# A vision transformer block on eight cores: VectorE's copies and biases moved to other engines, the relative-position sums in another bank, zero products in TensorE's order

### Which function is being tuned?

```python
h = tok(x, W, b, pos_embed)                       # (64, 36, 192), with cls_tok: 37 tokens
h = h + attn(layernorm(h))                        # 8 heads of 96; logits q.k / sqrt(96) + bias(rel_emb)
# second layer, on n = layernorm(h) * g1 + b1:
scores = sigmoid(n @ Wr + br)
idx = top_k(-scores, 6)                           # the routed tokens of each image
q, k, v = n @ Wq + bq, n @ Wk + bk, n @ Wv + bv   # 12 heads of 16
attn_out = softmax(q @ k.T / 4) @ v @ Wo + bo
pooled = sum(scores / (sum(scores) + 1e-6) * n)
mix_out = (n + scores * pooled) @ Wm + bm
h = h + n' + where(routed, attn_out, mix_out)     # n' = layernorm(h) without gain
out = h + gelu((layernorm(h) * g2 + b2) @ W1 + bf1) @ W2 + bf2
```

### Which lines change?

- Of the six copies of a fourth head's rows by VectorE, four become DMA moves from a ScalarE copy that now takes all 128 rows; two stay.
- VectorE no longer writes the last 64 columns of each normalised tile a second time: ScalarE copies them. The bias of the second attention's queries, keys, values and of the mix comes as a 112th row of the products; ScalarE copies the values and the turned keys. The remainders of the second and third set of weights, the epsilon additions of two layer norms and the share of each score go to GpSimd.
- The sums of the relative positions are taken and turned earlier, and the repeating product writes bank 0 in place of 6. The bias is laid out in two halves by heads in place of three parts by images.
- The order of calls changes on every engine, and so does the order of loads: the second set of weights is loaded once the moves are issued, the output projection behind it. Nine calls, with fifteen zero products of 128x128 by 128 columns in all, are put into TensorE's order.

```diff
-        TOK_BANK, N1_BANK = (0, 1, 2), (3, 4, 5)
+        TOK_BANK, N1_BANK = (0, 1, 2), (3, 4, 4)
         V_PAIR, QK_PAIR = (3, 0, 1), (2, 3, 0, 1, 2, 3)
         REL_BANK, REL_AT = 5, 400
-        REP_BANK = 6
+        REP_BANK = 0
         SCORE_BANK = (0, 1, 3, 0, 1, 0)
...
+            def move_last_head(c):
+                q, n = divmod(c, QCH)
+                sp.wait_ge(qk_copied, c + 1)
+                sp.dma_start(qk[n * TAIL:(n + 1) * TAIL, q * QUAD + QCH], qk_all_heads[D1:, q * QUAD + n]).then_inc(qk_moved[q], 16)
...
             sp.wait_ge(rel_copied, 1)
             sp.dma_start(a["bias_sums"], rel_row[:]).then_inc(sums_written, 16)
-            sp.dma_start(w_o[:], a["w_o"]).then_inc(ld_wo, 16)
             sp.wait_ge(sums_written, 16)
             sp.wait_ge(windows_zeroed, 2)
             row = a["bias_sums"]
             row = bass.AP(tensor=row.tensor, offset=row.offset, ap=[[1, TOKP], [RELW, H1], [1, TOK]])
             sp.dma_start(windows[0:TOKP].rearrange("p (h k) -> p h k", h=H1), row).then_inc(windows_read, 16)
-            sp.dma_start(rows[:, 0:FIRST_ROWS], a["rows"][:, 0:FIRST_ROWS]).then_inc(ld_rows, 16)
+            move_last_head(0)
+            move_last_head(1)
             sp.dma_start(vecs[:], a["vecs"]).then_inc(ld_vecs, 16)
+            move_last_head(3)
+            move_last_head(4)
             sp.wait_ge(qk_lo_ready, 1)
             sp.wait_ge(qk_hl_ready, 1)
             sp.dma_start(w_b0[:], a["w_b0"]).then_inc(ld_wb, 16)
-            sp.dma_start(w_b1[:], a["w_b1"]).then_inc(ld_wb, 16)
-            sp.dma_start(rows[:, FIRST_ROWS:], a["rows"][:, FIRST_ROWS:]).then_inc(ld_more_rows, 16)
-            sp.dma_start(k2_t[EH:], a["mask_k"]).then_inc(ld_masks, 16)
-            sp.dma_start(q2_heads[EH:], a["mask_q"]).then_inc(ld_masks, 16)
-            sp.dma_start(w_o2[0:EH], a["w_o2"][0:EH]).then_inc(ld_wo2, 16)
-            sp.dma_start(w_o2[EH:], a["w_o2"][EH:]).then_inc(ld_wo2, 16)
-            sp.wait_ge(vm_padded, 1)
-            sp.dma_start(vm2[GT:MIXP, :, E:], a["bm"]).then_inc(ld_bm, 16)
+            sp.dma_start(w_b1[0:E1], a["w_b1"]).then_inc(ld_wb, 16)
+            sp.dma_start(w_b1[E1:], a["w_b1"]).then_inc(ld_wb, 16)
+            sp.dma_start(w_o[:], a["w_o"]).then_inc(ld_wo, 16)
+            sp.dma_start(rows[:, 0:FIRST_ROWS], a["rows"][:, 0:FIRST_ROWS]).then_inc(ld_rows, 16)
...
+                pool.wait_ge(mv1_done, g + 1)
+                pool.tensor_scalar(ve1[0:n, g:g + 1], mv1[0:n, g, 1:2], EPS, None, ALU.add).then_inc(ve1_done, 1)
...
-            def lay_bias(j):
+            def lay_bias(q):
                 pool.wait_ge(rep_copied, 1)
-                if j == 0:
-                    pool.wait_ge(ld_const, 16)
-                at = slice(j * TOK, (j + 1) * TOK)
-                pool.tensor_tensor(bias[:, :, at], bias_rep[:], cst("apart", GT)[:, at].unsqueeze(1).broadcast_to([GT, H1, TOK]),
+                pool.wait_ge(ld_const, 16)
+                wide = [GT, QUAD, IMAGES[0], TOK]
+                pool.tensor_tensor(bias[:, heads(q)].rearrange("p h (j k) -> p h j k", j=IMAGES[0]), bias_rep[:, heads(q)].unsqueeze(2).broadcast_to(wide),
+                                   cst("apart", GT).rearrange("p (j k) -> p j k", j=IMAGES[0]).unsqueeze(1).broadcast_to(wide),
                                    ALU.add).then_inc(bias_ready, 1)
...
+                pool.wait_ge(wb_lo_ready, 1)
+                pool.wait_ge(wb_hl_hi, 1)
+                pool.tensor_tensor(w_b_hl[E1:], w_b1[E1:], w_b_hl[E1:].bitcast(F32), ALU.subtract).then_inc(wb_hl_ready, 1)
+                pool.wait_ge(wb_hl_ready, 1)
...
+            def share_of_scores(g):
+                n = ROWS[g]
+                pool.wait_ge(mine_done, g + 1)
+                pool.tensor_scalar(total_e[0:n, g:g + 1], total[0:n, g:g + 1], 1e-6, None, ALU.add).then_inc(total_e_done, 1)
...
+            def repeat_n1(g):
+                n = ROWS[g]
+                act.wait_ge(n1_ready, g + 1)
+                act.copy(n1[0:n, g, E:], n1[0:n, g, E0:E]).then_inc(n1_twice, 1)
...
-                act.copy(qk[:, c // QCH * QUAD + c % QCH], pair[QK_PAIR[c]][0:D1, :, 0:LIVE]).then_inc(qk_copied_act, 1)
+                p = D1 if c % QCH == QCH - 1 else 128
+                act.copy(qk_all_heads[0:p, c // QCH * QUAD + c % QCH], pair[QK_PAIR[c]][0:p, :, 0:LIVE]).then_inc(qk_copied, 1)
...
+            def copy_vm2(g):
+                n = ROWS[g]
+                act.wait_ge(vm2_done, g + 1)
+                act.wait_ge(bias2_padded, BIAS2_PADS)
+                act.copy(vm2[0:n, g], bank(VM_BANK, n, 0, 2 * E)).then_inc(vm2_copied, 1)
+
+            def copy_k2t(g):
+                n = ROWS[g]
+                act.wait_ge(k2_turned, g + 1)
+                act.copy(k2_t[0:EH, g, :, 0:n], y_bank(g, EH, 0, 2 * n).rearrange("p (k t) -> p k t", k=2)).then_inc(k2t_ready, 1)
...
-                for lo, hi, at in ((0, E, 0), (E0, E, E)):
-                    dve.tensor_scalar(n1[0:n, g, at:at + hi - lo], bank(TOK_BANK[g], n, lo, hi - lo), mv1[0:n, g, 0:1], rstd1[0:n, g:g + 1],
-                                      ALU.subtract, ALU.mult).then_inc(n1_ready, 1)
+                dve.tensor_scalar(n1[0:n, g, 0:E], bank(TOK_BANK[g], n, 0, E), mv1[0:n, g, 0:1], rstd1[0:n, g:g + 1],
+                                  ALU.subtract, ALU.mult).then_inc(n1_ready, 1)
...
-            def split_w_b():
-                dve.wait_ge(wb_hl_hi, 1)
-                dve.tensor_tensor(w_b_hl[E1:], w_b1[:], w_b_hl[0:E1].bitcast(F32), ALU.subtract).then_inc(wb_hl_ready, 1)
-
-            def split_w_f():
-                dve.wait_ge(wf_hl_hi, 1)
-                dve.tensor_tensor(w_f_hl[E1:], w_f1[:], w_f_hl[0:E1].bitcast(F32), ALU.subtract).then_inc(wf_hl_ready, 1)
...
-            def copy_qk(c):
+            def copy_last_head(q):
+                c = q * QCH + QCH - 1
                 dve.wait_ge(qk_done, c + 1)
-                n = c % QCH
-                dve.tensor_copy(qk[n * TAIL:(n + 1) * TAIL, c // QCH * QUAD + QCH],
-                                pair[QK_PAIR[c]][D1:128, :, 0:LIVE]).then_inc(qk_copied_dve, 1)
+                dve.tensor_copy(qk[D1 - TAIL:D1, q * QUAD + QCH], pair[QK_PAIR[c]][D1:128, :, 0:LIVE]).then_inc(last_head_copied, 1)
...
-            def copy_vm2(g):
-                n = ROWS[g]
-                dve.wait_ge(vm2_done, g + 1)
-                if g == 0:
-                    dve.wait_ge(ld_more_rows, 16)
-                    dve.wait_ge(vm_padded, 1)
-                dve.tensor_tensor(vm2[0:n, g], bank(VM_BANK, n, 0, 2 * E), bv_none[0:n], ALU.add).then_inc(vm2_copied, 1)
-
-            def bias_k2(g):
-                n = ROWS[g]
-                dve.wait_ge(k2_turned, g + 1)
-                dve.tensor_tensor(k2_t[0:EH, g, :, 0:n], y_bank(g, EH, 0, 2 * n).rearrange("p (k t) -> p k t", k=2),
-                                  bk.unsqueeze(2).broadcast_to([EH, 2, n]), ALU.add).then_inc(k2t_ready, 1)
 
             def q2_by_head(g):
                 s = SLOTS[g]
                 dve.wait_ge(gather_done, g + 1)
-                dve.tensor_tensor(q2[:, g, :, 0:s], x_bank(g, EH, GATHER_AT, 2 * s).rearrange("p (k s) -> p k s", k=2),
-                                  bq.unsqueeze(2).broadcast_to([EH, 2, s]), ALU.add).then_inc(q2_ready, 1)
-                dve.wait_ge(q2_ready, g + 1)
                 wide = [EH, 2, HC, s]
-                dve.tensor_tensor(q2_heads[0:EH, g, :, 0:HC * s].rearrange("p k (h s) -> p k h s", h=HC), q2[:, g, :, 0:s].unsqueeze(2).broadcast_to(wide),
+                dve.tensor_tensor(q2_heads[0:EH, g, :, 0:HC * s].rearrange("p k (h s) -> p k h s", h=HC),
+                                  x_bank(g, EH, GATHER_AT, 2 * s).rearrange("p (k s) -> p k s", k=2).unsqueeze(2).broadcast_to(wide),
                                   cst("headq", EH).unsqueeze(1).unsqueeze(3).broadcast_to(wide), ALU.mult).then_inc(q2h_ready, 1)
...
             def keep_warm(n):
-                zeros(n, pair[IDLE_BANK // 2][:, IDLE_BANK % 2])
+                pe.wait_ge(qk_copied, 4)
+                zeros(n, bank(WO_BANK, 128, 0, 512))
...
+            def keep_warm_late(n):
+                pe.wait_ge(h2_ready, G)
+                zeros(n, bank(WO_BANK, 128, 0, 512))
...
             def turn_rel():
                 pe.wait_ge(rel_summed, 1)
-                pe.wait_ge(n1_lo_ready, G)
+                pe.wait_ge(ld_ident, 16)
                 pe.transpose(bank(REL_BANK, H1, REL_AT, REL), rel_sums[:], ident[0:REL, 0:REL]).then_inc(rel_turned, 1)
 
             def repeat_bias():
                 pe.wait_ge(windows_read, 16)
                 pe.wait_ge(ld_const, 16)
-                pe.wait_ge(qk_copied_act, 2)
-                pe.wait_ge(qk_copied_dve, 2)
+                pe.wait_ge(v_copied_act, 2)
+                pe.wait_ge(v_copied_dve, 2)
                 pe.matmul(bank(REP_BANK, GT, 0, H1 * TOK), cst("flip", WIN), windows[:], start=True, stop=True).then_inc(rep_done, 1)
...
```

(163 more changed lines are left out.)

320 lines of the change are left out of this document (173 added, 147 removed).

### What did one profiled run look like?

How to read it: one execution, slowest core, us unless ns; L and a number is a source line. 1 busy time by engine, 2 the same in 40 slices (tenths; PEclk the granted TensorE clock), 3 DMA queues, 4 the chain that set the end, 5 groups by cost and what they waited for, 6 DMA issues and landing times.

```text
span 101.7 us, 1659 instructions; the slowest of 8 cores (98.3 to 101.7 us)
## 1 busy us (share of the span) xinstructions
PE 83.7 (82%) x539; PEld 73.8 (73%) x539; DVE 61.6 (61%) x183; ACT 40.6 (40%) x130; POOL 38.8 (38%) x63
## 2 busy tenths in 40 slices
PE   5955994699699958689997899599984589999980
PEld 5843983588598947588895888399862459999960
DVE  0002279933896795799878997895987970612110
ACT  0500056129544494976522230173424165533220
POOL 7300152306904908773953910202602981600000
PEclk9999999759999999999999999966999855799998
DMA  2989999202999990000000000000000000001100
GB/s 30 309 176 263 247 230 221 65 0 35 261 220 264 249 251 20 0 3 6 0 0 0 0 0 6 0 0 0 3 0 3 0 0 6 0 0 34 34 0 22
DMA packets 4284, 7.53 MB, mean 74 GB/s; under 512 B 1090, under 2 KB 2590, under 8 KB 4276
## 3 DMA queue, kind: packets, MB, share of 16 engines
q1 hardware_dynamic: 3748, 6.68, 27.3%
q10 hardware_dynamic: 528, 0.75, 3.1%
HBM read 7.20 MB, written 0.23 MB: 73 GB/s over the span
## 4 chain that ended last, share of the span: by engine, by line
PE 42%; DVE 23%; DMA 10%; POOL 8%; issue 7%; ACT 4%; SPq 2%; DVEq 0%; POOLq 0%
DMA w_v<-in_w_v 10%; PE pair L1341 6%; PE pair L1184 4%; POOL w_qk_lo L375 4%; PE pair L1172 3%; DVE w_v_hl L726 3%; DVE logits L764 2%; POOL bias L382 2%; DVE negmax L767 2%; DVE probs_t L779 2%; PE pair L1297 2%; DVE n L923 2%; PE pair L1323 2%; PE pair L1324 2%; PE pair L1282 2%
## 5 line engine op out<-in xcount | busy, mean ns | idle before, releaser
L554 ACT ACTIVATE logits<-logits,negmax 111x111 f32<-111x111 f32 (+1 forms) x24 | 8.7, 368 | 2.7 <-DVE negmax L767 2.7
L1060 PE MATMUL pair<-w_tok,x_t 128*111 128x192 f32 (+1 forms) x36 | 7.2, 349 | 2.6 <-DMA x_t<-in_x_t 2.5
L1184 PE MATMUL pair<-w_o,ctx_t 96*111 96x192 f32 (+1 forms) x48 | 8.7, 328 | 0.1
L1060 PEld LDWEIGHTS pair<-w_tok,x_t 128*111 128x111 f32 (+1 forms) x36 | 5.9, 179 | 3.7 <-DMA x_t<-in_x_t 2.0
L1184 PEld LDWEIGHTS pair<-w_o,ctx_t 96*111 96x111 f32 (+1 forms) x48 | 7.3, 165 | 0.6 <-ACT ctx_t L560 0.4
L390 POOL TENSOR_TENSOR probs<-logits,den_inv 111x444 f32<-111x444 f32 (+1 forms) x6 | 5.1, 844 | 6.8 <-DVE den_inv L772 6.8
L616 ACT ACTIVATE x_t<-pair,vecs 128x222 f32<-128x222 f32 (+1 forms) x12 | 4.6, 385 | 6.7 <-PE pair L1326 6.4
L705 DVE BATCH_NORM_STATS2 stats<-pair 111x6 f32<-111x192 f32 (+1 forms) x3 | 1.1, 361 | 9.6 <-PE pair L1064 9.6
L1341 PE MATMUL pair<-w_ff,x_t 128*111 128x192 f32 (+1 forms) x36 | 6.8, 331 | 0.0
L1172 PE MATMUL pair<-probs_t,v 111*96 111x111 f32 (+1 forms) x48 | 5.6, 258 | 1.3 <-DVE probs_t L779 1.3
L1172 PEld LDWEIGHTS pair<-probs_t,v 111*96 111x96 f32 (+1 forms) x48 | 4.9, 163 | 2.2 <-issue 1.2
(11 more groups left out here) (186 smaller groups left out, 263.6 us busy)
## 6 DMA issues: line engine op xcount, KB each, us to landing
w_qk<-in_w_qk SPq DMA_DIRECT2D x2, 384.0 KB, 8.8
w_tok<-in_w_tok ACTq DMA_DIRECT2D x2, 288.0 KB, 4.6
w_o<-in_w_o SPq DMA_DIRECT2D x1, 576.0 KB, 5.1
w_ff<-in_w_ff SPq DMA_DIRECT2D x1, 576.0 KB, 8.3
rows<-in_rows SPq DMA_DIRECT2D x1, 420.0 KB, 8.3
w_v<-in_w_v SPq DMA_DIRECT2D x2, 192.0 KB, 7.9
w_qk<-in_w_qk SPq DMA_DIRECT2D x2, 192.0 KB, 10.6
w_qk<-in_w_b SPq DMA_DIRECT2D x1, 384.0 KB, 4.8
```

Of the source, the lines that this page charges most:

```text
L554: act.activation(exp1[0:n, u, i * n:(i + 1) * n], logits[0:n, u, i * n:(i + 1) * n], ACT.Exp, bias=negmax[0:n, u, i:i + 1], accum_out=den1 ...
L1060: pe.matmul(out, x_of(g, c), w_tok[:, c], start=(c == 0), stop=False)
L1184: mm = pe.matmul(bank(WO_BANK, n, 0, E), ctx1_t[:, hd, cols(g)], w_o[:, hd], start=(hd == 0), stop=(hd == H1 - 1))
```

### How long did it take before?

| what | value |
|---|---|
| time, median of 3 runs | 102.6 us (102.33 to 103.62) |
| time of the profiled execution | 103.44 us |
| span of the profiled execution, slowest core | 101.7 us (others from 98.3 us) |
| mean granted TensorE clock, slowest core | 0.930 |
| busy PE / DVE / ACT / POOL | 83.7 / 61.6 / 40.6 / 38.8 us |
| shares of the chain that ended last | PE 42%, DVE 23%, DMA 10%, POOL 8%, issue 7%, ACT 4% |
| windows of the bias, from DMA issue to landing | 4.7 us |

### What was predicted before the run?

Between 32 and 82 us VectorE and TensorE were taken to pace the kernel in turn. From 102.6 us, 102.6 - 1.2 - 2.3 - 2.5 - 1.6 + 1.0 = 96.0 us, range 92.5 to 100.2 us.

### Faster or slower?

New time over old: 1.029, so slower.

The kernel became slower: 105.91 us, median of four runs (104.99 to 107.84), against 102.47 us (102.12 to 103.62) before; ratio 1.029, 95% interval 1.016 to 1.041. Times in this document are medians of all executions, while ratios and intervals leave out those that ran slow, with one die over 1% longer at a lower clock or more than 1.5% above the fastest of their kernel. The profiled execution of the changed kernel took 107.84 us, the longest of the four.

What follows compares the result with a forecast made beforehand.

Steps and rivals of the forecast that it cites:

- 1.0 us against the gain: Whole kernel: 1.0 us added for later ScalarE copies, remainders now on GpSimd and fifteen zero products of over 0.1 us each.
- the other side: First scores wait for fourth-head DMA moves, softmax 3 us later; loads reach projections late: 105 us; slower by over 2%, 0.05.
- The rest of VectorE's relief: Behind the second term: fewer VectorE copies, second halves of normalised tiles, bias additions and single-column operations; credited 2.5 us.
- the clock at 1.6 us: From 80 to 86 us: zero products fill TensorE's idle gap behind the last layer norm, where clock was 0.55; 1.6 us.
- the bias term: Before first softmax: earlier-turned relative-position row, sooner-free bank and half the bias sufficing bring the bias's end about 1.2 us forward.
- second term: On the chain: fourth-head copy (0.79 us), weight remainder (1.20 us) and some 0.3 us of another copy leave VectorE; 2.3 us.

### Why was the prediction wrong?

The forecast was 96.0 us, and faster with a chance of 0.87. The changed kernel takes 105.91 us, 3.4 us more than the kernel before (ratio 1.029, 1.016 to 1.041).

**The main cause of the outcome** is two placements that the sum did not contain, and that together cost more than the rest of the change brings: a load of weights that comes late, and GpSimd's subtractions that lie over instructions of VectorE. With the load of the output projection's weights put ahead of the moves of the fourth head, and GpSimd's subtractions for the feed-forward weights held back until VectorE had done the second group's normalisation, and nothing else altered, the kernel took 100.37 us, ratio 0.976 to the kernel before (0.971 to 0.981). The load alone brought the ratio from 1.029 to 1.005, the held-back subtractions from there to 0.976. The split is rougher than the sum, since the 1.005 rests on two of ten executions: by the medians of all the load brought 1.5 us and the held-back subtractions 4.5 us. Either way the overlap is the larger part, and it is on every core: from the first group's gain to the second feed-forward layer the eight cores took 35.5 to 36.8 us with it and 31.9 to 32.0 us without.

**The step that failed most: moving work to GpSimd was given no cost to VectorE.** The forecast put 1.0 us against the gain for all the moved and added work together, as if an engine off the chain took nothing from its neighbours. That is also less than its own parts: fifteen zero products of over 0.1 us each are 1.5 us by themselves. In the changed kernel GpSimd's two subtractions of 1.8 us lay over two VectorE instructions that read both of their large tensors from SBUF. Those took 2.18 and 1.77 us; with the subtractions held back they took 0.42 us each. TensorE waited 2.7 us for them on all eight cores, against 0.5 us, and its granted clock then fell from 1.00 to 0.50, the lower of its two levels: on one core of the kernel with only the load moved, the next projection took 2.84 us, and 1.52 us with both placements mended. The Trainium skill, SBUF — State Buffer, section Summary: rules for kernel authors, says that where a VectorE instruction has two SBUF inputs and the GpSimd operation beside it reads SBUF, the second one to issue is blocked in full until the first has finished. The trace agrees on who is held and for how long: each gain instruction ended 0.2 us after a subtraction, and with the subtractions held back to where they met instructions with one operand in PSUM, those kept their 0.33 us. The recorded starts agree for the second of the two and not for the first, which begins 0.16 us ahead of the subtraction. The kernel before ran one of these subtractions from 48.99 to 50.80 us, but beside instructions with one tensor in PSUM or only one in SBUF, which kept their 0.36 to 0.46 us; in the changed kernel the subtractions lie over the gain. They did so too with the output projection's load on time, so that load did not put them there; whether the new order or the other loads did was not tried.

**The late loads were seen, but as the other side.** The strongest way to a slower kernel was named as moves that hold the softmax back by 3 us and loads that come late to the projections, 105 us. That this number is near the measured one is luck. Its second half happened, its first did not: the four moves of the slowest core landed in 2.0 us (median), not 4.7, and in no core did TensorE wait for one; and the larger cost, the overlap, was not in it. The load of the output projection was issued at 35.0 us in place of 23.4 and took 9.6 us in place of 5.1, behind 768 KB of other weights. The slowest core waited 2.5 us for it and then ran some twelve microseconds at a clock of 0.50; between the first logits and the first gain it took 23.9 us where a core that did not wait took 17.3. With that load ahead of the second set of weights instead, but still behind the moves, the kernel took 108.55 us, since GpSimd then waited 4.6 us for the second set: the queue behind the moves was too long for either order of it.

**Term by term.** The bias was to be ready 1.2 us earlier, and the softmax with it. The bias was in fact laid out 2.5 us earlier, at 30.5 us against 32.9, but the first logits came at 33.7 us against 33.0 (medians of eight cores each), and at 33.5 to 35.0 us in the six edited kernels: TensorE's order has five chunks of queries and keys ahead of the first scores, before it was four, and it stopped 0.6 us for the copy of the bias. This term has the wrong sign. (The row of the relative positions is turned three value products earlier, not two.) The copies of the fourth head and the weight remainder off the chain were to bring 2.3 us; from the first logits to the first gain the kernel took 18.7 us and takes 17.3 us where the load is on time, so 1.4 us. The rest of VectorE's relief was put at 2.5 us, out of about 11 us of removed work where VectorE's busy time fell by 8.5, and the clock at 1.6 us. Together they were sized well once the overlap is gone: from the first gain to the second feed-forward layer 36.2 us before (median of eight cores), 31.9 us with both placements mended, 36.3 us in the changed kernel. The low clock of the kernel before from 80 to 86 us followed 2.0 us of waiting for GpSimd's normalising in the second attention, not a layer norm. The zero products do keep the clock: without them it is 0.50 to 0.65 from 80 to 84 us and the typical core about 2 us slower, though the time of the slowest core showed no difference (100.90 against 100.37 us).

Even with both placements mended the kernel stands at 100.4 and not at 96 us. By the stages above, 1.9 us of this are the wrong sign of the bias term and 0.9 us the smaller second term; that is an estimate, from medians of cores. In the profiled execution of the mended kernel the slowest core also began its logits at 36.3 us, 2.2 us later than the slowest core of before; what decides which core opens late was not tried.

### What carries over to other kernels?

When work is moved to an engine that has time, look up what its neighbour reads during those microseconds: here a GpSimd operation on SBUF cost nothing beside VectorE instructions with one tensor in PSUM, or only one in SBUF, and held those with two large tensors in SBUF until it had ended. A DMA queue that must wait for a computed value makes everything behind it late; issue the loads that have no such wait first, and sum the bytes up to the first use. And price a wait of TensorE on the chain with what can follow it: here a wait of 2.5 us was followed by some twelve microseconds at half clock and waits of 2.7 us by three to seven, while the cores that waited 0.6 to 1.4 us for the same load kept the full clock.

### What did the runs show that was not expected?

- The overlap reached an instruction of 18 columns: the choice of slots took 1.38 us beside a subtraction and 0.29 us otherwise, with one tensor and two single-column scalars as its operands. Why this one was held up, and other instructions with one tensor in SBUF were not, is not shown.
- In the records the blocked gain instruction begins at 62.54 us, 0.16 us ahead of the subtraction that it waits for; another GpSimd operation ran from 62.02 to 62.73 us. A recorded start of VectorE is no proof that it had its operands.
- The kernel before pays the same price: VectorE's subtraction of 64x768 took 1.97 us beside GpSimd's and 0.95 us alone. The longest and the shortest record of one line of VectorE, side by side, would have shown it ahead of the change.
- The same transfer of 576 KB took 6.7 us to land on core 0 and 9.6 us on core 2 of one execution. In the stages around that load core 2 was 6.6 us longer, most of the 8.0 us between the spans of the two cores.
